# Two blocks on one core: expert GEMM 1 of the second half image issued ahead of the first half's GEMM 2, and a store's wait moved across the border of the blocks

### What does this kernel compute?

```python
x = x + L0(_gn(x))      # layer 0: a Mamba block, then an MLP, over 1024 tokens an image
x = x + L1(_gn(x))      # layer 1: a mixture of 4 experts, each pixel takes its top 2

# L0: LayerNorm, in_proj to xm and z, causal conv of 3 taps and SiLU, x_proj to dt, B, C
dt = jax.nn.softplus(dt @ dt_proj_w.T + dt_proj_b)
def step(hst, inp):                      # state: 768 channels x 16
    dA_t, dBu_t, C_t = inp
    hst = dA_t * hst + dBu_t
    return (hst, jnp.einsum('bdn,bn->bd', hst, C_t))
y = (ys.transpose(1, 0, 2) + xc * D) * jax.nn.silu(z)
t = gelu((y @ out_proj_w.T) @ mlp_w1.T + mlp_b1) @ mlp_w2.T + mlp_b2

# L1: gate, then every expert on every pixel, weighted by coef (0 where it isn't chosen)
hdn = relu(einsum('bchw,edc->ebdhw', x, w1) + b1)      # GEMM 1 of an expert
y = einsum('ebdhw,eod->ebohw', hdn, w2) + b2           # GEMM 2
out = einsum('ebohw,ebhw->bohw', y, coef)
```

### What was edited?

- Layer 1: GEMM 1 of expert 0 of the second half image (AHEAD = 3 blocks of 9 products) is issued by `gate_pe` behind `first_mm`, ahead of the first GEMM 2, and left out of its place in `body`. Its `normalise` moves from `body` to the end of `gate_dve` and into `gate_act`, behind the ninth Relu.
- The border: SP no longer waits for the last store in layer 0's block. `normalise` of image 0 on DVE and SP's load of the second half of image 7 wait for it in the next block.
- The gate's loads of x1 move from POOL to SP: loads 0 to 3 into the list of stage ("O", 0), load m to stage ("G", m-4).
- Layer 0: state 8 joins the spread states (SPREAD_MASK 10310 to 10566), BURST_QUOTA goes from 1 to 4, pads in ORDER move (the sequence of the stages stays), and LAGS changes.

```diff
-ORDER = ("Y3 Y4 Y5 pad:3:0:0 pad:5:0:12 DT3 GN0 pad:5:19:7 O0 DT4 DT5 O1 O2 MU0 M1.0 M1.1 "
-         "pad:1:0:0 M1.2 M1.3 pad:1:7:1 VAR0 M1.4 M1.5 pad:0:6:4 pad:2:6:2 XM0 XM1 XM2 pad:0:10:4 "
-         "M2.0 pad:3:4:0 XM3 M2.1 XM4 XM5 M2.2 Z0 Z1 XP0 Z2 M1.6 M1.7 M1.8 M1.9 pad:0:3:0 M1.10 "
-         "M1.11 pad:3:14:0 Y0 Y1 pad:3:3:0 M2.3 DT0 M2.4 DT1 pad:0:5:0 Y2 M2.5 DT2 Z3 Z4 CT0 Z5")
+ORDER = ("Y3 Y4 pad:3:0:0 Y5 pad:5:3:11 DT3 GN0 pad:5:19:8 O0 DT4 DT5 O1 O2 MU0 M1.0 M1.1 M1.2 "
+         "M1.3 pad:1:6:1 VAR0 M1.4 pad:0:7:3 M1.5 pad:1:0:0 pad:2:4:2 XM0 XM1 XM2 M2.0 pad:3:6:0 "
+         "XM3 M2.1 pad:0:9:5 XM4 XM5 M2.2 Z0 Z1 XP0 Z2 M1.6 pad:0:3:0 M1.7 M1.8 M1.9 M1.10 M1.11 "
+         "pad:3:14:0 Y0 Y1 pad:3:4:0 M2.3 DT0 M2.4 DT1 pad:0:5:0 Y2 M2.5 DT2 Z3 Z4 CT0 Z5")
-LAGS = {"Y.dve": 1, "Y.pool": 1, ...
+LAGS = {"Y.dve": 1, "Y.pool": 2, ...
+AHEAD = 3
-BURST_QUOTA = 1
-SPREAD_MASK = 10310
+BURST_QUOTA = 4
+SPREAD_MASK = 10566
...
-        def gate_load(eng, loads):
-
-            if 0 in loads:
-                e_zp.wait(eng, Unit(NB - 1, 1))
-                e_op.wait(eng, Unit(NB - 1, 0))
-                e_st.wait(eng, Unit(EARLY - 1, 1))
-            for n in loads:
+        def gate_load(n):
+            def sync(eng):
+                if n == 0:
+                    e_zp.wait(eng, Unit(NB - 1, 1))
+                    e_op.wait(eng, Unit(NB - 1, 0))
+                    e_st.wait(eng, Unit(EARLY - 1, 1))
                 if n >= 4:
                     eng.wait_ge(s_egm, n - 3)
                 eng.dma_start(places[n % 4], x_half(x1_d, Unit(n // HALVES, n % HALVES)))\
                    .then_inc(s_gx[n % 4], 16)
+            return sync
...
+                loads[("O", 0)] = [gate_load(m) for m in range(4)]
+                for m in range(4, EARLY * HALVES):
+                    loads[("G", m - 4)] = [gate_load(m)]
...
-                e_st.wait(eng, Unit(NB - 1, 1))
...
-                gate_load(eng, range(0, 4))
                 for q in range(2 * E):
-                    gate_load(eng, range(4 + q, 5 + q))
                     expert_low(eng, q)
-                gate_load(eng, range(4 + 2 * E, EARLY * HALVES))
...
+        def hidden_mm(eng, u, h, q):
+            e, m = q // KC, q % KC
+            if q >= len(hbank):
+                e_rl.wait(eng, u, q - len(hbank))
+            else:
+                e_rl.wait(eng, u, E * KC + q - len(hbank), back=1)
+            for k in range(KC):
+                if q == 0:
+                    e_nl.wait(eng, u, k)
+                mm = product(eng, hbank[q % 4][:, :], 0, e, k, m, xg_hi[:, h, k, :],
+                             xg_lo[:, h, k, :], k == 0, k == KC - 1)
+            e_w1.inc_by(mm)
...
                 wait_image(e_lx[h], eng, b)
+                if isinstance(b, int) and b == 0:
+                    x1_stored.wait(eng, Unit(NB - 1, 1))
...
-                if last and h:
+                if begun or (last and h):
                     following = None
...
+                                if KC * e + m >= (AHEAD if first else 0):
+                                    hidden_mm(eng, u, h, KC * e + m)
...
             dv.own(eng)
+            normalise(eng, "dve", 0, 1)
...
             for h in range(HALVES):
+                if h:
+                    x1_stored.wait(eng, Unit(NB - 1, 1))
                 eng.dma_start(last_x[h], x1_d[EARLY, :, :, h * T:(h + 1) * T]).then_inc(s_x[h], 16)
...
-            for q in range(8, E * KC):
+            first_relu(eng, 8)
+            normalise(eng, "act", 0, 1)
+            for q in range(9, E * KC):
                 first_relu(eng, q)
...
             for q in range(9, E * KC):
                 first_mm(eng, q)
+            for q in range(AHEAD):
+                hidden_mm(eng, Unit(0, 1), 1, q)
```

More of the change, by code:

```diff
@@ L55 @@
 XB = 3
-ORDER = ("Y3 Y4 Y5 pad:3:0:0 pad:5:0:12 DT3 GN0 pad:5:19:7 O0 DT4 DT5 O1 O2 MU0 M1.0 M1.1 "
[3 rows of a table removed]
-LAGS = {"Y.dve": 1, "Y.pool": 1, "Z.act": 4, "O.act": 3, "M1.act": 0, "M2.dve": 1, "MU.dve": 1,
-        "MU.act": 1, "VAR.act": 0, "VAR.pool": 5, "XM.act": 0, "XM.pool": 2, "XM.act2": 2,
-        "XP.act": 12, "XP.sync": 0, "CT.dve": 6, "DT.act": 0, "DT.pool": 5, "GN.act": 1,
[8 rows of a table removed]
+ORDER = ("Y3 Y4 pad:3:0:0 Y5 pad:5:3:11 DT3 GN0 pad:5:19:8 O0 DT4 DT5 O1 O2 MU0 M1.0 M1.1 M1.2 "
[3 rows of a table added]
+LAGS = {"Y.dve": 1, "Y.pool": 2, "Z.act": 4, "O.act": 1, "M1.act": 0, "M2.dve": 1, "MU.dve": 1,
+        "MU.act": 3, "VAR.act": 1, "VAR.pool": 6, "XM.act": 0, "XM.pool": 2, "XM.act2": 2,
+        "XP.act": 11, "XP.sync": 2, "CT.dve": 7, "DT.act": 1, "DT.pool": 6, "GN.act": 2,
[9 rows of a table added]
+AHEAD = 3
 def lag(name, i, engine):
@@ L171, in build @@
         gate = Gate(consts, st1, eps)
-        layer0(nc, a, sem, psum, ident, st1, gn0, eps, x_d, x1_d, b_d, we_d, big, vv, consts, gate)
-        layer1(nc, a, sem, psum, ident, eps, x1_d, w_d, we_d, out_d, consts, big, gate)
+        x1_stored = layer0(nc, a, sem, psum, ident, st1, gn0, eps, x_d, x1_d, b_d, we_d, big, vv, consts, gate)
+        layer1(nc, a, sem, x1_stored, psum, ident, eps, x1_d, w_d, we_d, out_d, consts, big, gate)
 class Experts:
@@ L1726, in _, with layer1 @@
                 program(eng, "pe")
-def layer1(nc, a, sem, psum, ident, eps, x1_d, w_d, we_d, out_d, consts, big, gate):
+        return e_st
+def layer1(nc, a, sem, x1_stored, psum, ident, eps, x1_d, w_d, we_d, out_d, consts, big, gate):
     with ExitStack() as ctx:
@@ L1857, in body @@
                             for m in range(KC):
-                                q = KC * e + m
-                                if q >= len(hbank):
-                                    e_rl.wait(eng, u, q - len(hbank))
-                                else:
-                                    e_rl.wait(eng, u, E * KC + q - len(hbank), back=1)
-                                for k in range(KC):
-                                    if q == 0:
-                                        e_nl.wait(eng, u, k)
-                                    mm = product(eng, hbank[q % 4][:, :], 0, e, k, m,
-                                                 xg_hi[:, h, k, :], xg_lo[:, h, k, :],
-                                                 k == 0, k == KC - 1)
-                                e_w1.inc_by(mm)
+                                if KC * e + m >= (AHEAD if first else 0):
+                                    hidden_mm(eng, u, h, KC * e + m)
                         if e == 1:
```

### What does the profiler show before the change?

The page is one execution under the profiler, slowest core; times in us unless marked ns, Lnnn a source line. Parts: engine busy times, 40 slices in busy tenths (PEclk is TensorE's granted clock), DMA queues, the critical chain, the costliest instruction groups (busy, mean ns, idle before and its releaser), DMA issues. The chain is left out here.

```text
span 4151.8 us, 48913 instructions
## 1 busy us (share of the span) xinstructions
PE 3821.5 (92%) x15543; PEld 2298.5 (55%) x15543; DVE 3386.0 (82%) x4528; ACT 2644.3 (64%) x4226; POOL 2628.1 (63%) x1601
## 2 busy tenths in 40 slices
PE   6779898999898999999999999999979889999999
PEld 3444554455454545554545454555544468888887
DVE  6898989899899899898989899999998055555554
ACT  4667686777777776867776867677764333334333
POOL 1888878887878797878788888888786300000000
PEclk8789999999999999999999999999989989999999
DMA  5122222222222222221222222222222741111111
GB/s 186 44 71 68 88 81 80 73 89 64 89 70 90 96 64 94 68 89 64 90 68 83 79 87 73 87 67 89 73 78 89 275 161 41 41 40 40 40 40 36
DMA packets 152359, 336.80 MB, mean 81 GB/s; under 512 B 15900, under 2 KB 16284, under 8 KB 151620
## 3 DMA queue, kind: packets, MB, share of 16 engines
q1 hardware_dynamic: 142240, 291.18, 21.6%
q0 software_dynamic: 9136, 38.43, 2.5%
q10 hardware_dynamic: 756, 4.44, 0.3%
HBM read 298.80 MB, written 35.19 MB: 80 GB/s over the span
## 5 line engine op out<-in xcount | busy, mean ns | idle before, releaser
L609 POOL TENSOR_TENSOR vv<-big,bb 128x1536 f32<-128x1536 f32 x512 | 1768.2, 3454 | 554.5 <-DVE hh L679 448.6
L679 DVE TENSOR_TENSOR_SCAN hh<-bank,vv 128x512 f32<-128x512 f32 x1536 | 1851.4, 1213 | 144.5 <-ACT bank L651 90.3
L651 ACT ACTIVATE bank<-big,a_neg 128x512 f32<-128x512 f32 x1536 | 1044.0, 689 | 676.1 <-DVE hh L679 669.1
L747 PEld LDWEIGHTS bank<-ident,hh 128*128 128x128 f32 x6144 | 767.3, 147 | 1070.1 <-DVE yy L721 513.0
L747 PE MATMUL bank<-ident,hh 128*128 128x128 f32 x6144 | 1038.4, 291 | 243.3 <-DVE yy L721 151.6
L721 DVE SCALAR_TENSOR_TENSOR yy<-bank,ct,yy 128x384 f32<-128x384 f32 x1760 | 1033.6, 600 | 111.5 <-PE bank L747 106.5
L898 PE MATMUL bank<-hid,wring 128*128 128x512 f32 x1152 | 554.5, 599 | 5.9 <-ACT hid L882 5.9
L867 PE MATMUL bank<-tt,wring 128*128 128x512 f32 x1152 | 554.9, 594 | 1.5 <-issue 1.5
L1949 POOL DMA_DIRECT2D out<-xb x16 | 12.0, 753 | 834.8 <-DVE xb L1944 834.8
L1900 ACT ACTIVATE big<-bank,vv 128x512 f32<-128x512 f32 x180 | 123.9, 688 | 365.4 <-PE bank L1808 365.3
L1004 PE MATMUL bank<-xn,w_in 128*128 128x512 f32 x576 | 281.2, 604 | 2.2 <-DVE xn L992 2.2
(11 more groups left out here) (203 smaller groups left out, 4805.4 us busy)
## 6 DMA issues: line engine op xcount, KB each, us to landing
bb<-b_rows SPq DMA_DIRECT2D x512, 256.0 KB, 3.3
wring<-in_w_m SPq DMA_DIRECT2D x192, 384.0 KB, 3.1
xn<-in_x SPq DMA_DIRECT2D x16, 768.0 KB, 4.7
xr<-in_x SPq DMA_DIRECT2D x16, 768.0 KB, 6.2
x_scratch<-xr SPq DMA_DIRECT2D x16, 768.0 KB, 5.1
xb<-x_scratch SPq DMA_DIRECT2D x16, 768.0 KB, 4.5
out<-xb POOLq DMA_DIRECT2D x16, 768.0 KB, 3.9
big<-in_x SPq DMA_DIRECT2D x14, 768.0 KB, 4.5
```

What stands on the lines that cost most here:

```text
L609: product = eng.tensor_tensor(vv[:, k % 2, :, :], wu[:, js, :], bb[:, k % NBB:k % NBB + 1, :].to_broadcast([P, G3, T]), ALU.mult)
L651: e_da.inc_by(eng.activation(da[t % NDA][:, :], dt[:, j, :], ACT.Exp, scale=a_neg[:, j, n:n + 1]))
L679: e_scan.inc_by(eng.tensor_tensor_scan(hh[:, k % 2, i, :], da[(G3 * k + i) % NDA][:, :], vv[:, k % 2, i, :], 0.0, ALU.mult, ALU.add))
L747: ins = eng.transpose(ht[c % NHT][:, i * P:(i + 1) * P], hh[:, k % 2, i, c * P:(c + 1) * P], ident[:, :])
```

### How long did it take before?

| | |
|---|---|
| time, median of 3 runs | 4151.98 us (4151.21 to 4154.17) |
| the profiled execution | 4153.58 us, span 4151.8 us |
| granted PE clock, mean | 0.956 |
| PE busy | 3821.5 us, 92% |
| DVE busy | 3386.0 us, 82% |
| ACT busy | 2644.3 us, 64% |
| POOL busy | 2628.1 us, 63% |
| DMA | 336.80 MB, mean 81 GB/s |

### Did it help?

Change in run time: -0.59%.

The changed kernel takes 4129.56 us (median of 4 runs, 4128.31 to 4130.62), the kernel before 4153.07 us (4 runs, 4151.21 to 4156.35). The ratio is 0.9941, 95% interval 0.9927 to 0.9955: 0.6% faster. The forecast was 4128.5.

The account below looks back on a forecast made before the run. PE and DVE hold each other in turn in layer 0's steps; PE alone bounds layer 1. Terms -7.5 (mask), -8 (last step), -2.5 (border), -5.5 (GEMM 1 ahead) sum to -23.5 us: 4128.5 us, range 4113 to 4145.

Parts of the forecast that it names:

- The sum: Whole kernel: -7.5 - 8 - 2.5 - 5.5 = -23.5 us, predicted time 4128.5 us.
- The likeliest case: Whole kernel: the forecast itself, -23.5 us to 4128.5 us, given a chance of 0.54.
- Order and lags at nothing: Layer 0 full steps: moved pads and lags only move work among slots with idle engine time, cost nothing.
- The mask: Layer 0 scans, 16 units: slot 25 gains 0.63 us each, POOL's addition costs 0.33 in half; sum -7.5 us.
- My sign of being wrong: Layer 0: steps moving by more than 1 us either way would mean a pad or lag carries a chain.
- The last step: Layer 0's last step, gate loads on SP: -8 us, bounds -14 and +1.5.
- the first stall: PE's 5.87 us loss in layer 0's last step: stays, between 1 us shorter and 1.5 us longer.
- the second: PE's second stall in layer 0's last step: goes, 5.6 us, as the fifth copy precedes the last ACT half.
- Rival (a): Layer 0's last step gains nothing, stores land as late as before: 4136.5 us, chance 0.12.
- The border: Between the blocks, 3.13 us after DVE's last instruction: -2.5 us, bounds -3.1 and -1.
- GEMM 1 ahead: Layer 1: 27 products fill PE's 6.31 us wait for the first hb_lo; -5.5 us, bounds -6.1 and -3.7.

### Why was the prediction right, and where it was not?

**The sum.** -6.7 - 9.1 - 1.8 - 6.6 = -24.2 in place of -23.5. Three terms are inside their bounds; layer 1, at -6.6, is outside its -6.1. The likeliest case is the one that came, but that the sum came within 1 us is in part luck: behind three of the four the parts are not as I had them.

**Order and lags at nothing: this step failed.** I listed the pads' effect on PE as "Y5 and M1.2 to M1.5 move by half a slot at most" and left out VAR0. Alone, the new order costs 21 us in the scans, 15.8 of them in slot 9 because of VAR0's six products. In the changed kernel it costs nothing outside slot 3 (3011.5 and 3011.7 us), since the mask takes the waiting multiply-add away. The reason that I gave, that the moved work lies "on engines with idle time in those slots", is no reason for PE: what matters is which transposes the moved products get in front of, and who waits for these.

**The mask: right places, both sizes too small.** Slot 25 gives 0.80 us in a full unit, the time by which DVE itself could start sooner; I took PE's wait of 0.63. That is 12.0 us in the changed kernel (12.6 with the mask alone) in place of 10.1. PE's wait for the scan went, and a wait of 0.80 us for the next multiply-add stands there now, so it followed DVE rather than limiting it. POOL's addition costs 0.64 us in seven units with the old order (0.52 with the new), where I had 0.33 in eight: the slack of 0.67 us in slot 15 returns only 0.34. Slot 9 gave 0 in the old order, as worked out. In the new order it is worth 1.1 us a unit, 17 in all, which only repays the order. Outside slot 3 the gain is 9.7 us against my 7.5; slot 3, which the forecast doesn't have, is 2.9 us longer than before. The two differences cancel in the 6.7, and that is luck.

**The steps.** My sign of being wrong came: I named a step that moves by more than 1 us either way. Units 1 to 14 move by -2.4 to +1.4 us (from first scan to first scan). Units 4 and 5 together take 392.6 us where they took 393.4. Slot 3 makes the moves upward; without it the units of a first half gain 0.2 to 1.7 us and those of a second half 0.1 to 0.5. In slot 25 PE no longer waits for a scan, and DVE's scans wait 0.7 us a step more for ACT (13.2 us over two steps, 11.8 before), both as forecast.

**The last step: the sum right, the shares wrong.** I gave the first stall to the loads (it "stays") and the second to the order. By itself the order brings 4.3 us, by itself the move of the loads brings 8.8, together 9.1. (Both are against the one trace of the kernel before; against the 129.2 us of the mask alone they are 1.8 and 6.3.) With the old order the loads on SP take the first stall away; with the new one the Gelu has a fifth ACT half ahead of it, as I had worked out, keeps its stall, and it is the second that goes. Either way one is left. Rival (a) is excluded by the loads put back on POOL, 4.6 us. The transfers do share the DMA engines, 389 GB/s and 1.00 busy in the second window above, but the store left 7 us sooner all the same, because no load in front of it waits 21 us for PE. The Trainium skill (DMA: Bandwidth & Descriptors, Issuing engines are not separate DMA queues) counts only issue time as what a second issuer saves; by that the term would be near 0, and the measurement decides against it here.

**The border.** 1.8 us by the trace and 1.9 with the wait put back, forecast 2.5: of the 2.85 us by which SP is sooner, 1.0 are lost before the first product. PE idles 2.95 us in front of its first product on the landed x1, at 3326.71, where it idled 0.47 before; in both kernels that product starts 9 to 10 us behind the issue of the load (9.3 before, 9.9 after).

**GEMM 1 ahead.** The holes are where they were forecast, 1.59 (1.8) and 0.59 us (0.6), without the slow clock. The forecast was 5.5 us and the stretch gave 6.6, but 1.5 of these the edit has no part in. Before, the first nine products of the experts take 0.63 us or more each; the later ones take 0.39:

```profile
3349.54 0.63 PE L1806 MATMUL bank<-xg_hi,we_hi 128*128 128x512 f32 x1
```

In the trace of the changed kernel only the first two are slow; in its repeat with the old quota the first ten are. Like against like, with all nine slow, layer 1 takes 803.7 us before and 798.6 in the repeat: 5.1 us for the edit. With all of them fast it takes 802.0 us with AHEAD = 0 and 796.7 with the loads back on POOL, which has AHEAD = 3: 5.3 us. So the term was 5.1 to 5.3 us, and the rest was the clock at those products, granted at 0.50 in the first pair and 1.00 in the second; the changed kernel's own trace has 0.78 there.

**Still open.** Slot 3 takes from 5.19 to 8.18 us in units 1 to 14, the long ones where the granted clock is low (0.62 to 0.78 over the slot in the changed kernel, 1.00 in the short ones, and PE busy throughout in both). It carries the whole difference between the changed kernel and the same with the old order, and 3.1 us of the 3.4 between two kernels with the same order, so the order isn't shown to be its cause. What decides in which units it is long was not tried.

### What carries over to other kernels?

Two edits of a written order are not to be priced apart: here one removed a waiter of the very transposes that the other delayed. Outside slot 3, alone they gave -9.7 and +19.2 us, together -9.7, and the better kernel (4118.35 us) drops the new order and keeps half of the mask. Before two traces are compared, look where one kernel differs from its own repeat: here the start of layer 1 and slot 3 made 1.5 and some 3 us that no edit had earned. When work moves on a full engine, look up what it now stands in front of and whether anything waits for that; "there is idle time in the slot" doesn't answer it. A transfer that has to leave on time doesn't belong behind another that waits for a semaphore in the same queue, whatever the DMA engines are doing.

### What did the runs show of the hardware?

The scans of one layer 0 repeat to within a microsecond (3108.2 to 3109.1 us in five traces, and twice 3105.4 us on two chips with the old order), but one slot doesn't: slot 3 of units 1 to 14 takes 5.2 to 5.4 us, or 6.5 to 8.2 where the granted clock has fallen. In the changed kernel's slot 3 of unit 4 the window shows a clock of 0.60:

```profile
876.00:886.00 10.00, 9.09 (x24) 5.10 (x25) 7.05 (x10) 5.25 (x11) 9.51 (x5) 0.60 0.16 54
1074.50:1084.00 9.50, 8.01 (x34) 4.66 (x35) 8.50 (x11) 7.61 (x14) 9.21 (x7) 1.00 0.17 59
```

The second line is unit 5, at full clock, in a slot of 5.20 us. Over 16 units slot 3 adds up to between 86.6 and 94.1 us in kernels that all have the old order and so the same work in that slot.
